# Channel-major output by 64x64 tiles, an earlier bias product, gelu in halves and other homes for W1 and W2 in an eight-core block kernel

## The chip, the cores and the metric

The kernel runs on the 8 cores of one Trainium2 chip: two cores share each of the 4 images, and the cores exchange nothing. The metric is the device time of the slowest core in microseconds (us), as the median of 3 runs. Each core has TensorE (PE; its weight loads are shown apart as PEld), VectorE (DVE), ScalarE (ACT), GpSimd (POOL) and SyncE (SP), which here issues every DMA. Waits between engines are semaphores.

## The reference, cut to what matters

Layer 0 is two 3x3 convolutions with a gate and a causal attention over 4096 tokens, and layer 1 an attention without softmax. What the change touches is the last step, a layer in which 64 experts choose tokens:

```python
logits = einsum('bsd,ed->bse', x, gate_w) + gate_b
probs = softmax(logits, axis=1)                       # over the 4096 tokens
vals, idx = top_k(probs.transpose(0, 2, 1), 8)        # 8 tokens for each expert
pooled = einsum('bked,bke->bed', gathered, topv)
h = gelu(einsum('ebd,edh->ebh', [pooled, 1], weight1))   # 64 x (128+1) x 512, W1 and its bias row
out = einsum('ebh,eho->ebo', [h, 1], weight2)            # 64 x (512+1) x 128, W2 and its bias row
outputs[b, idx] += out * topv                         # scattered back to the tokens
t = t + outputs
```

## The kernel before, in words

Each core computes its whole image up to the experts and 64 of the 128 output channels. All numbers are fp32; on TensorE one fp32 product is recorded as two instructions.

Up to about 321 us the order of the work is set by a planner (`plan`, from tables of costs) that interleaves convolutions and attention on each engine. Behind that the order is written out by hand; this tail is what the change touches. Its stages, with the lines of the profile:

- L888 to L912: the second attention as a product with G, a second layer norm, the turn of the normalised tokens (z2) and the logits, of both halves of the tokens in rows 0 to 63 and 64 to 127.
- L927, "t1": the residual T (128 tokens by 64 channels a piece) is put into PSUM banks 0 to 3 by products with the identity, where the final products later add to it. It signals `t1_ps`.
- L680, `stay_warm(15)`: 15 products of the identity with itself that nobody reads, while DVE chooses each expert's 8 tokens (L1512 to L1565). Four `p_out` signals follow, one for each 512 tokens of p, the chosen probabilities.
- L941 and L950: p is turned, copied by ACT or DVE, and used as weights to pool z2; `pool_ps` counts 4 such products. L963 turns the pooled tokens (`poolt_ps`), DVE copies them into the block matrix pd (L1598, `pd_out`).
- L968: the bias rows of W1 enter PSUM as one product. L975: 16 groups of 4 products with W1, one MB each, in four column strips of 32; `ffn1` counts the groups.
- L1196 gelu on ACT, L981 the turn of h, L1603 its copy on DVE, L992 the products with W2: 2 rounds (k) of 4 chunks (c) by 4 strips (j). In each round the 4 strips wait for one MB of W2 each (`wb_in`).
- L1607, L1611 pick each expert's own output, L1002 places it, L1618 scales it and adds the bias of W2 (oo), L1010 scatters it onto the tokens by products with p, L1623 and L1200 copy the 4 banks, and SP stores each (L659, 256 KB).

W1 is 16 pieces and W2 8 pieces, of 1 MB each. SP issues them in program order and waits in between until a buffer is free. W1 goes to ten slots over the convolutions' buffers (`wa`), 3 more (`late`), both halves of zt and half of T. W2 goes to the other half of T, `left`, `probs`, and five slots of `wa` again, which come free as L975 gets on.

## Time and profile before

| | |
|---|---|
| median of 3 runs | 406.78 us (405.88 to 410.9) |
| the profiled execution | 406.82 us |
| its span, slowest core (core 3) | 404.8 us |
| spans of all cores | 401.1 to 404.8 us |
| PE busy | 356.8 us, 88% |
| DVE busy | 269.7 us, 67% |
| DMA moved | 34.09 MB |

The span is the time from the first to the last instruction of a core; 2.0 us of the profiled execution lie outside it. Times in rows count from the span's start. A matmul's end is modelled, so starts are safer than ends.

### The profile page before, as it was taken

Reading aid. Unit: us, or ns where it says so; the run is one execution under the profiler, and the core shown is the slowest. Engines: PE = TensorE matmul, PEld = TensorE weight load, DVE = VectorE, ACT = ScalarE, POOL = GpSimd, SP = SyncE. Lnnn points to the kernel's source line nnn. Section 1 sums busy time; section 2 is a strip of 40 time slices with the busy share of each in tenths; the row PEclk is TensorE's granted clock in tenths of the full one; section 3 lists DMA queues with packets and bytes.
Section 4 is the critical chain, followed back from the end, with each engine's and each line's share of the span. In section 5 each row is a group of like instructions: output and inputs, shape, how many; then the busy total and the mean of one; then the engine's idle time right before and its main releaser. Section 6 shows DMA issues by size and latency. Waiting matters only on the chain. (4 is left out here: it accounts for less than half of the span.)

```text
span 404.8 us, 6470 instructions; the slowest of 8 cores (401.1 to 404.8 us)
## 1 busy us (share of the span) xinstructions
PE 356.8 (88%) x2398; PEld 260.2 (64%) x2398; DVE 269.7 (67%) x608; ACT 177.9 (44%) x305; POOL 131.5 (32%) x147
## 2 busy tenths in 40 slices
PE   4656798899999999899999979989988868999986
PEld 2456788788988887786775755644634655385225
DVE  4999956584956957857958868979731367482023
ACT  2433416355425344444446536556577216931001
POOL 0464486777863343240230220200210026500000
PEclk9768799999999999999999999999999996999999
DMA  7710111100000000001000009709700091539952
GB/s 167 187 47 2 33 34 32 50 2 2 0 2 2 27 2 26 2 0 28 1 2 26 2 0 309 238 0 300 245 2 0 17 285 48 208 109 319 316 193 104
DMA packets 8031, 34.09 MB, mean 84 GB/s; under 512 B 1344, under 2 KB 1984, under 8 KB 4800
## 3 DMA queue, kind: packets, MB, share of 16 engines
q1 hardware_dynamic: 8000, 33.68, 26.7%
q8 instruction: 19, 0.31, 0.3%
q14 instruction: 12, 0.10, 0.1%
HBM read 32.62 MB, written 1.05 MB: 83 GB/s over the span
## 5 line engine op out<-in xcount | busy, mean ns | idle before, releaser
L1126 ACT ACTIVATE ex<-ps 128x512 f32<-128x512 f32 (+1 forms) x136 | 75.0, 586 | 63.4 <-PE ps L791 47.5
L695 PE MATMUL ps<-cp,w2s 128*128 128x256 f32 (+2 forms) x624 | 94.3, 288 | 4.5 <-issue 2.5
L1345 DVE TENSOR_REDUCE mpart<-ps 128x1 f32<-128x512 f32 (+2 forms) x144 | 86.1, 637 | 17.3 <-PE ps L769 16.8
L695 PEld LDWEIGHTS ps<-cp,w2s 128*128 128x128 f32 x624 | 85.3, 193 | 11.4 <-issue 6.0
L791 PE MATMUL ps<-qm,kst 128*128 128x512 f32 (+2 forms) x144 | 53.4, 400 | 3.7 <-DVE qm L1376 2.9
L769 PE MATMUL ps<-kst,qst 128*128 128x512 f32 (+2 forms) x144 | 56.3, 407 | 0.4 <-ACT ex L1126 0.3
L695 PE MATMUL ps<-xp,w1s 128*128 128x256 f32 (+1 forms) x252 | 40.7, 316 | 8.7 <-DVE xp L1281 7.1
L695 PEld LDWEIGHTS ps<-xp,w1s 128*128 128x128 f32 x252 | 36.7, 213 | 13.9 <-issue 7.9
L818 PE MATMUL ps<-ex,vs 128*17 128x512 f32 (+2 forms) x288 | 38.4, 562 | 3.5 <-ACT ex L1126 3.5
L791 PEld LDWEIGHTS ps<-qm,kst 128*128 128x128 f32 x144 | 26.4, 188 | 17.4 <-ACT ex L1126 8.5
L769 PEld LDWEIGHTS ps<-kst,qst 128*128 128x128 f32 x144 | 26.7, 189 | 16.1 <-ACT ex L1126 6.4
L1655 POOL TENSOR_TENSOR p<-p 128x256 f32<-128x256 f32 x24 | 21.3, 889 | 36.9 <-ACT p L1078 36.9
L1680 POOL TENSOR_SCALAR rs<-mv 128x4 f32<-128x4 f32 x8 | 1.8, 228 | 96.3 <-issue 86.4
L1078 ACT ACTIVATE p<-ps 128x512 f32<-128x512 f32 x24 | 14.3, 595 | 33.4 <-PE ps L695 29.2
L1667 POOL TENSOR_TENSOR c<-p 128x512 f32<-128x512 f32 x8 | 12.2, 1526 | 26.8 <-DVE p L1303 26.8
L1656 POOL TENSOR_TENSOR p<-p 128x256 f32<-128x256 f32 x24 | 19.4, 806 | 0.0
L1303 DVE SCALAR_TENSOR_TENSOR p<-ps,cols,p 128x512 f32<-128x512 f32 x16 | 11.9, 747 | 9.6 <-POOL p L1656 7.4
L408 POOL TENSOR_TENSOR z2t<-T 128x512 f32<-128x512 f32 x7 | 8.1, 1156 | 27.8 <-DVE T L1298 19.9
L1156 ACT ACTIVATE z<-T,rs 128x128 f32<-128x128 f32 x28 | 11.6, 485 | 7.2 <-DVE rs L1505 7.2
L818 PEld LDWEIGHTS ps<-ex,vs 128*17 128x17 f32 x288 | 5.0, 95 | 12.9 <-ACT ex L1126 7.6
L1281 DVE TENSOR_TENSOR xp<-zt,xp 128x1280 fp32r<-128x1280 f32 (+1 forms) x7 | 11.0, 1574 | 3.1 <-ACT xp L1069 3.1
L1384 DVE TENSOR_TENSOR xn<-ps,xn 128x512 f32<-128x512 f32 x8 | 5.5, 684 | 11.0 <-PE ps L843 11.0
(201 smaller groups left out, 602.3 us busy)
## 6 DMA issues: line engine op xcount, KB each, us to landing
wa<-in_f SPq DMA_DIRECT2D x15, 1024.0 KB, 12.0
late<-in_f SPq DMA_DIRECT2D x3, 1024.0 KB, 9.1
xn<-in_x_nat SPq DMA_DIRECT2D x8, 256.0 KB, 3.2
zt<-in_f SPq DMA_DIRECT2D x2, 1024.0 KB, 7.7
T<-in_f SPq DMA_DIRECT2D x2, 1024.0 KB, 8.3
xi<-in_x_cm SPq DMA_DIRECT2D x6, 320.0 KB, 3.0
T<-in_w SPq DMA_DIRECT2D x1, 1152.0 KB, 10.6
left<-in_f SPq DMA_DIRECT2D x1, 1024.0 KB, 8.7
```

The source lines that it names most:

```text
L695: mm = pe.matmul(acc[:, a, dst, :], w[:, wi, dy, form, lo:lo + C], x[:, xi_, src, form, :], start=(m == wi == xi_ == 0), stop=(m >= HALF - ...
L769: mm = pe.matmul(bank[:, 0:w], qst[:, g % 2, 128 * r:128 * r + 128], kst[:, GT * c:GT * c + w], start=True, stop=(c < g))
L791: mm = pe.matmul(bank[:, at:at + w], kst[:, 128 * i:128 * i + 128], qm[:, g % 2, q0:GT], start=True, stop=not diag)
L818: mm = pe.matmul(pvbank[QUAD * q:QUAD * q + VW, q0:GT], vs[:, i, :], e[:, at:at + w], start=(i < 4 and not (g == 0 and i > 0)), stop=(i >= ...
L1078: act.activation(mc, conv_bank((k, g, "sum")), ACT.Copy).then_inc(m_copied.sem, 1)
L1126: act.activation(ex[:, n % ESL, 0:w], ring(("exp", g, u))[:, 0:w], ACT.Exp).then_inc(e_out.sem, 1)
L1156: ins = act.activation(z2[:, 128 * tile:128 * tile + 128], T[:, tile, :], ACT.Identity, bias=rs[:, n % LS, 2, r:r + 1], scale=rs[:, n % LS ...
L1303: ins = dve.scalar_tensor_tensor(out=(sg if k == "c2b" else ya).rearrange("p (n a) -> p a n", a=2), in0=own, scalar=cols[:, col:col + 1], ...
L1345: dve.tensor_reduce(mpart[:, g % 2, r, c:c + 1], ring(st)[:, 0:w], AX.X, ALU.max).then_inc(smax.sem, 1)
L1655: pool_e.tensor_tensor(ms[:, 0:GT // 2], mc[:, 0:GT // 2], mc[:, GT // 2:], ALU.add)
L1656: pool_e.tensor_tensor(ms[:, GT // 2:], mc[:, 0:GT // 2], mc[:, GT // 2:], ALU.subtract).then_inc(m_added.sem, 1)
L1667: pool_e.tensor_tensor(c3[:, GT * g:GT * g + GT], ya, sg, ALU.mult).then_inc(c3_out.sem, 1)
```

## The change

Four edits, all behind 321 us but for a memset of oo that falls away at the start.

1. **Channel-major output.** t1 makes 32 products of a 128x64 piece of T with the identity, in place of 16 of the identity with 128 columns of T: channels now lie on the partitions. oo is one 128x64 tile in place of a block-diagonal one, made in one instruction. The 16 final products of 128 columns become 8 of 512 columns, each on 64 rows and 64 columns of the array; for token group n and half h, `out_rows` says which 64 partitions of bank n they go to.
2. **The bias product of W1** moves from behind the pooling to behind t1, ahead of `stay_warm(15)`, and from bank 4 to bank 7. The turned pooled tokens take bank 4.
3. **gelu, the turn of h and its copy** run in two halves of 256 columns; the products with W2 of the first two chunks wait for the first half alone.
4. **Homes.** `late` has 6 slots, so all 16 pieces of W1 are issued before `lin_ps`. `left` becomes the second half of zt. W2 goes to zt, T (both halves), left, probs, z2 (both halves) and `wa` slot 0, behind `lin_ps`, `t1_ps`, `p_out`, `pool_ps` and the first `ffn1`.

The order on TensorE from the last logits to the first products with W1 (ps is PSUM, con the identity, fb the bias rows, xc constants that place them). Before:

```order
L912 MATMUL ps<-z2t,gws 64x512 x2
L927 MATMUL ps<-T,con 128x128 x16
L680 MATMUL ps<-con 128x128 x15
L941 MATMUL ps<-con,p 128x128 x8
L950 MATMUL ps<-z,z2t 64x128 x8
L941 MATMUL ps<-con,p 128x128 x4
L950 MATMUL ps<-z,z2t 64x128 x8
L941 MATMUL ps<-con,p 128x128 x4
L950 MATMUL ps<-z,z2t 64x128 x16
L963 MATMUL ps<-foldr,pacc 128x64
L968 MATMUL ps<-fb,xc 128x512
L975 MATMUL ps<-wa,pd 32x512 x40
```

and now:

```order
L920 MATMUL ps<-z2t,gws 64x512 x2
L938 MATMUL ps<-con,T 64x128 x32
L945 MATMUL ps<-fb,xc 128x512
L688 MATMUL ps<-con 128x128 x15
L957 MATMUL ps<-con,p 128x128 x8
L966 MATMUL ps<-z,z2t 64x128 x8
L957 MATMUL ps<-con,p 128x128 x4
L966 MATMUL ps<-z,z2t 64x128 x8
L957 MATMUL ps<-con,p 128x128 x4
L966 MATMUL ps<-z,z2t 64x128 x16
L979 MATMUL ps<-foldr,pacc 128x64
L986 MATMUL ps<-wa,pd 32x512 x40
```

The bias product stands eight rows earlier, ahead of the 15 fillers, whose number is the same.

The loads on SP from the small weights of the experts to the first store (in_f is W1 under `late`, and W2 where the line is that of `load_w2`, L616 before and L621 now). Before:

```order
L612 DMA late<-in_f 128x2048 x3
L612 DMA zt<-in_f 128x2048 [waits lin_products]
L612 DMA zt<-in_f 128x2048
L612 DMA T<-in_f 128x2048 [waits t1_products]
L616 DMA T<-in_f 128x2048
L616 DMA left<-in_f 128x2048 [waits p_out]
L616 DMA probs<-in_f 128x2048
L616 DMA wa<-in_f 128x2048 [waits ffn1] x5
L659 DMA out_tokens<-T 128x512 [waits sum_dve]
```

and now:

```order
L617 DMA late<-in_f 128x2048 x6
L621 DMA zt<-in_f 128x2048 [waits lin_products]
L621 DMA T<-in_f 128x2048 [waits t1_products]
L621 DMA T<-in_f 128x2048
L621 DMA zt<-in_f 128x2048 [waits p_out]
L621 DMA probs<-in_f 128x2048
L621 DMA z<-in_f 128x2048 [waits pool_products]
L621 DMA z<-in_f 128x2048
L621 DMA wa<-in_f 128x2048 [waits ffn1]
L667 DMA out_tokens<-T 128x512 [waits sum_dve]
```

Five loads of W2 waited for products with W1; one does now.

The diff, cut to its changed lines with the line beside them:

```diff
@@ -69,7 +69,7 @@
...
 HC = HID // 128
-LATE_SLOTS = 3
+LATE_SLOTS = 6
 CONV_SLOTS = 10
@@ -314,7 +314,7 @@
         keep = ExitStack()
-        zt = sb("zt", [128, TOK], c=keep)
+        zt = sb("zt", [128, TOK + 8], c=keep)
         T = sb("T", [128, TOK // 128, C], c=keep)
@@ -332,7 +332,7 @@
...
         oc = sb("oc", [128, 2, CH], c=keep)
-        oo = sb("oo", [128, 2, CH], c=keep)
+        oo = sb("oo", [128, CH], c=keep)
@@ -364,7 +364,6 @@
...
         z2 = sb("z2", [128, TOK], c=tail)
-        left = sb("left", [128, HT + 8], c=tail)
         probs = sb("probs", [128, HT + 8], c=tail)
@@ -420,13 +419,13 @@
         on_T = T[:, :, :].rearrange("p (s x) c -> p s (x c)", s=2).rearrange("p s (j h) -> p s j h", j=EQ)
-        on_zt = zt[:, :].rearrange("p (s j h) -> p s j h", s=2, j=EQ)
         wa_at = [wa[:, i, :, :] for i in range(CONV_SLOTS)] + [late[:, s, :, :] for s in range(LATE_SLOTS)]
-        wa_at += [on_zt[:, s, :, :] for s in range(2)] + [on_T[:, 0, :, :]]
-        as_w2 = [v.rearrange("p j h -> p (j h)").rearrange("p (c o) -> p c o", c=HC)
-                 for v in [on_T[:, 1, :, :]] + [wa[:, i, :, :] for i in range(2 * EQ - 3)]]
-        wb_at = as_w2[0:1] + [v[:, 0:HT].rearrange("p (c o) -> p c o", c=HC) for v in (left, probs)] + as_w2[1:]
+        left = zt[:, HT:TOK + 8]
+        wb_at = [zt[:, 0:HT], on_T[:, 0, :, :].rearrange("p j h -> p (j h)"), on_T[:, 1, :, :].rearrange("p j h -> p (j h)"),
+                 left[:, 0:HT], probs[:, 0:HT], z2[:, 0:HT], z2[:, HT:TOK], wa[:, 0, :, :].rearrange("p j h -> p (j h)")]
+        wb_at = [v.rearrange("p (c o) -> p c o", c=HC) for v in wb_at]
         om = z2t[:, :, :].rearrange("p a (i o) -> p a i o", o=CH)
@@ -545,6 +544,12 @@
...
+        def out_rows(n, h):
+            at = E * ((h + n) % 2)
+            return slice(at, at + E)
         def pool_tiles(n):
@@ -640,19 +645,22 @@
...
             sp.wait_ge(lin_ps.sem, lin_ps.at(GROUPS - 1))
-            for i in range(CONV_SLOTS + LATE_SLOTS, NI - 1):
-                load_w1(i)
+            load_w2(0)
             sp.wait_ge(t1_ps, 1)
-            load_w1(NI - 1)
-            load_w2(0)
+            load_w2(1)
+            load_w2(2)
             sp.wait_ge(p_out, PAIRS)
-            for i in range(1, 3):
-                load_w2(i)
-            for i in range(3, 2 * EQ):
-                sp.wait_ge(ffn1, i - 2)
-                load_w2(i)
+            load_w2(3)
+            load_w2(4)
+            sp.wait_ge(pool_ps, 4)
+            load_w2(5)
+            load_w2(6)
+            sp.wait_ge(ffn1, 1)
+            load_w2(7)
             for n in range(4):
@@ -924,9 +932,17 @@
             for t in range(TOK // 256):
-                mm = pe.matmul(ps[:, t // 4, 128 * (t % 4):128 * (t % 4) + 128], ident, T[:, t::TOK // 256, 0:CH],
-                               start=(t % 4 == 0), stop=False, skip_group_check=True)
+                n = t // 4
+                for h in range(2):
+                    rows = out_rows(n, h)
+                    mm = pe.matmul(ps[rows, n, 128 * (t % 4):128 * (t % 4) + 128], T[:, TOK // 256 * h + t, 0:CH], ident,
+                                   start=(t % 4 == 0), stop=False, skip_group_check=True)
             mm.then_inc(t1_ps, 1)
+            pe.wait_ge(s_fb, 64)
+            pe.wait_ge(logit_out.sem, logit_out.at(PAIRS - 1))
+            pe.matmul(ps[:, 7, :], xc[0:E, X_SEL:X_SEL + 128], fb1[:, :], start=True, stop=False, skip_group_check=True)
@@ -960,31 +976,28 @@
...
             pe.wait_ge(tot, 1)
-            pe.matmul(ps[:, 7, 0:E], pacc[:, :], foldr[:, :], start=True, stop=True).then_inc(poolt_ps, 1)
-            pe.wait_ge(s_fb, 64)
-            pe.matmul(ps[:, 4, :], xc[0:E, X_SEL:X_SEL + 128], fb1[:, :], start=True, stop=False, skip_group_check=True)
+            pe.matmul(ps[:, 4, 0:E], pacc[:, :], foldr[:, :], start=True, stop=True).then_inc(poolt_ps, 1)
...
                 for j in range(EQ):
-                    mm = pe.matmul(ps[QUAD * j:QUAD * j + QUAD, 4, :], pd[:, EQ * i + j, :], wa_at[i][:, j, :],
+                    mm = pe.matmul(ps[QUAD * j:QUAD * j + QUAD, 7, :], pd[:, EQ * i + j, :], wa_at[i][:, j, :],
                                    start=False, stop=(i == NI - 1), skip_group_check=True)
...
-            pe.wait_ge(gelu, 1)
-            for c in range(HC):
-                mm = pe.transpose(ps[:, 5, 128 * c:128 * c + 128], hs[:, 128 * c:128 * c + 128], ident)
-            mm.then_inc(h_ps, 1)
-            pe.wait_ge(ht_out, 1)
+            for half in range(2):
+                pe.wait_ge(gelu, half + 1)
+                for c in range(HC // 2):
+                    at = HID // 2 * half + 128 * c
+                    mm = pe.transpose(ps[:, 4 + half, 128 * c:128 * c + 128], hs[:, at:at + 128], ident)
+                mm.then_inc(h_ps, 1)
             for k in range(2):
                 for c in range(HC):
+                    if k == 0 and c % (HC // 2) == 0:
+                        pe.wait_ge(ht_out, c // (HC // 2) + 1)
                     for j in range(EQ):
@@ -1004,13 +1017,13 @@
...
-            pe.wait_ge(oo_out, 2)
+            pe.wait_ge(oo_out, 1)
             for n in range(4):
-                for t in range(4 * n, 4 * n + 4):
-                    mm = pe.matmul(ps[:, n, 128 * (t % 4):128 * (t % 4) + 128], p[:, 128 * t:128 * t + 128],
-                                   oo[:, :, :].rearrange("p h c -> p (h c)"), start=False, stop=True,
-                                   skip_group_check=True)
-                mm.then_inc(fin, 1)
+                for h in range(2):
+                    rows = slice(E * h, E * h + E)
+                    mm = pe.matmul(ps[out_rows(n, h), n, :], oo[rows, :], p[rows, GT * n:GT * n + GT], start=False,
+                                   stop=True, skip_group_check=True)
+                    mm.then_inc(fin, 1)
@@ -1193,10 +1206,12 @@
...
             act.wait_ge(ffn1, NI)
-            act.activation(hs[:, :], ps[:, 4, :], ACT.Gelu).then_inc(gelu, 1)
+            for half in range(2):
+                cut = slice(HID // 2 * half, HID // 2 * (half + 1))
+                act.activation(hs[:, cut], ps[:, 7, cut], ACT.Gelu).then_inc(gelu, 1)
             for n in range(1, 4, 2):
-                act.wait_ge(fin, n + 1)
+                act.wait_ge(fin, 2 * (n + 1))
                 act.activation(res[:, GT * n:GT * n + GT], ps[:, n, :], ACT.Copy).then_inc(res_act, 1)
@@ -1207,7 +1222,6 @@
...
             dve.memset(vs[:, :, DV:VW], 1.0)
-            dve.memset(oo[:, :, :], 0.0)
             dve.memset(p[:, HT:HT + 8], BIG).then_inc(s_big, 1)
@@ -1595,12 +1609,14 @@
...
                 at = slice(QUAD * j, QUAD * j + step * (NI - 1) + 1, step)
-                dve.tensor_copy(blocks[:, at], ps[:, 7, NI * j:NI * j + NI]).then_inc(pd_out, 1)
+                dve.tensor_copy(blocks[:, at], ps[:, 4, NI * j:NI * j + NI]).then_inc(pd_out, 1)
...
-            dve.wait_ge(h_ps, 1)
-            dve.tensor_copy(ht[:, :, :].rearrange("p c n -> p (c n)"), ps[:, 5, :]).then_inc(ht_out, 1)
+            for half in range(2):
+                dve.wait_ge(h_ps, half + 1)
+                dve.tensor_copy(ht[:, HC // 2 * half:HC // 2 * (half + 1), :].rearrange("p c n -> p (c n)"),
+                                ps[:, 4 + half, 0:HID // 2]).then_inc(ht_out, 1)
@@ -1613,13 +1629,11 @@
...
             dve.wait_ge(fbr_out, 1)
-            for h in range(2):
-                rows = slice(E * h, E * h + E)
-                dve.scalar_tensor_tensor(out=oo[rows, h, :], in0=ps[rows, 4, 0:CH], scalar=sums[rows, 3:4],
-                                         in1=fbr[rows, :], op0=ALU.mult, op1=ALU.add).then_inc(oo_out, 1)
+            dve.scalar_tensor_tensor(out=oo[:, :], in0=ps[:, 4, 0:CH], scalar=sums[:, 3:4], in1=fbr[:, :], op0=ALU.mult,
+                                     op1=ALU.add).then_inc(oo_out, 1)
             for n in range(0, 4, 2):
-                dve.wait_ge(fin, n + 1)
+                dve.wait_ge(fin, 2 * (n + 1))
                 dve.tensor_copy(res[:, GT * n:GT * n + GT], ps[:, n, :]).then_inc(res_dve, 1)
@@ -1800,6 +1814,7 @@
...
         b, half = divmod(core, CORES // B)
-        tokens = r.results[core]["out_tokens"].reshape(4, 128, 4, 2, CH).transpose(3, 0, 2, 1, 4)
+        tokens = r.results[core]["out_tokens"].reshape(4, 2, CH, GT).transpose(1, 0, 3, 2)
+        tokens = np.stack([tokens[::1, ::2], tokens[::-1, 1::2]], axis=2)
         o[b, :, CH * half:CH * half + CH] = tokens.reshape(TOK, CH)
     return o.reshape(B, IH, IW, C)
```

## Rows read from the trace of the kernel before

**Rows 1.** The chain that ended last, core 3: start, length, what.

```profile
369.20 1.05 PE ps L968 x2
...
374.75 16.50 DMA wa<-in_f
...
391.29 3.63 PE ps L992 x26
...
397.88 3.85 PE ps L1010 x32
```

**Rows 2.** Timeline, t1 to pooling: start, length, engine, line, count, [idle before <- what ended it].

```profile
354.48 3.65 PEld L927 LDWEIGHTS ps<-T,con 128*128 128x128 f32 x32 [0.81 <-issue]
358.05 3.43 PEld L680 LDWEIGHTS ps<-con 128*128 128x128 f32 x30
358.16 3.51 PE L680 MATMUL ps<-con 128*128 128x128 f32 x30
361.84 0.42 PEld L941 LDWEIGHTS ps<-con,p 128*128 128x128 f32 x4 [0.36 <-DVE p L1565]
361.84 1.26 PE L941 MATMUL ps<-con,p 128*128 128x128 f32 x8 [0.17 <-DVE p L1565]
366.41 1.97 PE L950 MATMUL ps<-z,z2t 128*64 128x128 f32 x32
```

**Rows 3.** Timeline, from the pooled tokens to the products with W1.

```profile
368.42 0.29 DVE L1590 COPY pacc<-ps 128x128 f32<-128x128 f32 x1 [1.22 <-PE ps L950]
...
369.31 0.43 DVE L1598 COPY pd<-ps 128x16 f32<-128x16 f32 x4 [0.59 <-PE ps L963]
...
370.18 0.16 PEld L975 LDWEIGHTS ps<-wa,pd 128*32 128x32 f32 x8 [0.76 <-DVE pd L1598]
```

**Rows 4.** Timeline, gelu to the first products with W2, and an earlier ACT row.

```profile
316.38 0.38 ACT L1126 ACTIVATE ex<-ps 128x256 f32<-128x256 f32 x1 [0.59 <-PE ps L794]
...
384.19 0.60 ACT L1196 ACTIVATE hs<-ps 128x512 f32<-128x512 f32 x1 [17.39 <-PE ps L975]
384.84 0.66 PE L981 MATMUL ps<-con,hs 128*128 128x128 f32 x4 [0.72 <-ACT hs L1196]
385.54 0.69 DVE L1603 COPY ht<-ps 128x512 f32<-128x512 f32 x1 [15.65 <-PE ps L981]
386.28 0.62 PE L992 MATMUL ps<-T,ht 128*32 128x512 f32 x1 [0.78 <-DVE ht L1603]
...
386.30 0.62 PE L992 MATMUL ps<-wa,ht 128*32 128x512 f32 x1
...
386.73 0.59 PE L992 MATMUL ps<-T,ht 128*32 128x512 f32 x1
```

**Rows 5.** Timeline, the two rounds with W2, core 3.

```profile
389.99 0.69 DVE L1607 TENSOR_TENSOR z2t<-ps,xc 128x512 f32<-128x512 f32 x1 [3.76 <-PE ps L992]
...
394.95 0.69 DVE L1607 TENSOR_TENSOR z2t<-ps,xc 128x512 f32<-128x512 f32 x1 [3.20 <-PE ps L992]
```

**Rows 6.** The same two rows, core 7 (span 404.3 us).

```profile
389.95 0.69 DVE L1607 TENSOR_TENSOR z2t<-ps,xc 128x512 f32<-128x512 f32 x1 [3.76 <-PE ps L992]
394.45 0.69 DVE L1607 TENSOR_TENSOR z2t<-ps,xc 128x512 f32<-128x512 f32 x1 [2.71 <-PE ps L992]
```

**Rows 7.** Windows: stretch, length, busy of each engine, granted clock, DMA share, GB/s.

```profile
371.50:384.20 12.70, 12.63 (x120) 3.64 (x112) 0.00 (x0) 0.01 (x1) 0.00 (x0) 1.00 1.00 321
400.60:404.00 3.40, 1.12 (x11) 0.93 (x9) 0.69 (x1) 0.60 (x1) 0.00 (x0) 1.00 0.81 307
```

**Rows 8.** Timeline, the end: oo, the first copy, the stores.

```profile
397.23 0.60 DVE L1618 SCALAR_TENSOR_TENSOR oo<-ps,sums,fbr 64x64 f32<-64x64 f32 x2 [0.53 <-PE ps L1002]
...
399.08 0.69 DVE L1623 COPY T<-ps 128x512 f32<-128x512 f32 x1 [1.25 <-PE ps L1010]
399.80 2.92 SPq L659 DMA_DIRECT2D out_tokens<-T  x4
```

**Rows 9.** DMA issues: what, count, size, median us to landing.

```profile
out_tokens<-T SPq DMA_DIRECT2D x4, 256.0 KB, 2.1
```

## The prediction, made before the changed kernel was run

> **What bounds the kernel now.** I read the page first: the diff touches nothing ahead of 321 us but a memset on VectorE, so the first four fifths are taken as they are. Then the chain that ended last, from 368 us on [rows 1]: it runs through the bias product L968 (1.05 us), the products with W1, then 16.50 us named as the DMA of a piece of W2, the second round with W2 from 391.29, and the final products. The DMA's 16.50 us are not lost time, since TensorE worked through most of them; what is lost is read from the timeline. One round with W2 is 8 passes. Its four column strips start together (386.28 to 386.30) and the next pass starts 0.43 us later [rows 4], so a round is 8 x 0.43 = 3.43 us. VectorE's first step behind each round starts at 389.99 and 394.95 [rows 5]: 4.96 us apart, so 1.53 us of the second round were spent waiting for W2. On core 7 the distance is 4.50 [rows 6], a wait of 1.07.
>
> All sums are against the profiled execution: 404.8 us of span and 406.82 us in all, 0.04 above the median of 406.78.
>
> **Edit 4, homes: -1.53.** Before, a MB takes 3.27 us at the 321 GB/s that the full stream shows [rows 7], and nine pieces were issued from 358.4 on, five of them behind products with W1. Now W1 is issued in full before `lin_ps`, and seven pieces are left at 358 us: two behind t1 (landed by about 367.5), two behind `p_out` at 363.7 (by about 374), two behind pooling at about 369 (by about 381), one behind the first W1 group (by about 384.5). The second round needs the last four at about 389, so some 4.5 us are to spare, and the wait goes on every core. Core 3 without its 1.53 spans 403.3, core 7 without its 1.07 spans 403.2: the slowest core stays about the slowest. SP's queue is in program order, but what stands behind each wait is only the next piece, and the stores come last. I cost the traffic that moves ahead of 345 us at nothing: no instruction there waits for it.
>
> **Edit 3, halves: -0.74.** Before, gelu to first product with W2 is 384.19 to 386.28 = 2.09 us: 0.60 gelu, 0.66 turn, 0.69 copy and three handovers of 0.04 to 0.05 [rows 4]. For half the columns: gelu 0.38 (an ACT row of 256 columns from PSUM [rows 4]); two turns 0.41 (four take 0.66 and start 0.125 apart); copy 0.42 (between 0.29 for 128 columns [rows 3] and 0.69 for 512, the slope of the two); handovers 0.14. Sum 1.35, so 0.74 less. The second half runs about 0.4 behind the first, while the first two chunks keep TensorE 4 x 0.43 = 1.7 us: hidden. Bounds: 0.4 (the second half's turn, which stands ahead of the first product in TensorE's queue, is late) and 0.9.
>
> **Edit 2, bias product: +0.65 and -0.37.** What it leaves: pd is filled by four copies from 369.31, the last of which ends at about 369.75, and the products with W1 start at 370.18 [rows 3]. Without L968 in front they could start at about 369.81: -0.37. What it joins: t1, the bias product and the 15 fillers now stand in one TensorE queue ahead of the first turn of p. The fillers' last weight load starts at about 361.29 (first 358.05, 3.43 us, the last 0.19 long), so TensorE could take the turn at about 361.4; p comes at 361.84 [rows 2]. That is the cover: 0.44 us by the weight loads, 0.17 by the idle time that the matmul row shows. The bias product costs 1.05 [rows 1], and the fillers are still 15, so the turn of p starts 1.05 - 0.44 = 0.6 to 1.05 - 0.17 = 0.9 later; I take 0.65, since weight loads go back to back in this stretch. From there to pooling TensorE is busy without a gap that could take it up (32 pool products from 366.41 [rows 2], the copy behind them at 368.42), so all of it arrives. Bounds 0 and 1.05.
>
> **Edit 1, output: -0.28 and -0.60, and t1 at nothing.** t1 is 32 instructions from 354.48 to 358.05 = 3.57 us before. Now 64 with 64 columns, of which two strips can run at once: the pool products have that very shape, 32 of them in 1.97 us with a last one of 0.27 [rows 2], 0.055 each, so 64 x 0.055 = 3.5. oo in one instruction of the two (0.60 together, 397.23 [rows 8]): -0.30 less a little for the last filler, -0.28.
>
> The final products took 3.85 us [rows 1]. Eight of 512 columns, two passes each, are 16 x 0.43 = 6.83 us one by one. They lie on four 64x64 tiles, each rows-half with each columns-half. Column strips do run side by side [rows 4]; no row of this trace has two products on different rows of the array, so that is unpriced, from 1.7 us (four tiles at once) to 6.83 (none). I take four at once, as the strips' queues do not wait for each other. The first bank is then ready at about 0.1 + 0.43 + 0.59 = 1.12 behind the start, as before (399.08 - 397.88 = 1.20), the last at 1.97.
>
> But what ends the span is the stores. Before, four stores of 256 KB are issued from 399.80 to 402.7 [rows 8], the last at 402.39, 4.50 behind the start of the products; it lands 2.1 later [rows 9]: 6.6. The engines move the MB from 400.6 to 404.0 with a share of 0.81 [rows 7], so it is 2.75 us of full DMA. Now the first store is issued at 1.12 + 0.03 + 0.69 = 1.84, as early as before (1.92); its data start 0.8 later (400.6 - 399.80), run 2.75 and land 0.55 after that (402.39 + 2.1 = 404.5 against 403.95): 5.95. So the faster products are worth 6.6 - 5.95 = 0.6 and not the 2 us that they are shorter: the stores' bytes take over. Bounds: 1.45 if the stores overlap as if alone (last issue at 3.05 + 2.1 = 5.15), 0.2 if tiles run in pairs only.
>
> **Sum:** -1.53 - 0.74 + 0.65 - 0.37 - 0.28 - 0.60 = -2.87; 406.82 - 2.87 = **403.9 us**, 0.7% less.
>
> **Rivals.** (a) *One bank, one writer.* Both halves of a token group write bank n, on different partitions. If the two row halves exclude each other there, group 0 is ready one product (0.85) later and the stores begin at 2.71; 0.8 + 2.75 + 0.55 more give 6.8, so the term is +0.2 in place of -0.6: 404.7. For it: no row shows two row halves at once. Against: they are different partitions. The Trainium skill, "TensorEngine Tiling (Array Packing)", section "Restrictions and Gotchas", says that different row tiles cannot access one PSUM bank at the same time; by that rule the two halves would take turns, and the sum would be this rival's. No run here shows it yet.
>
> (b) *Slower than before: the 64x64 tiles run one by one.* The place is the final products; 6.83 us, the last bank ready at 0.1 + 15 x 0.43 + 0.59 = 7.1, its copy (0.60) and store behind it land at 9.85 in place of 6.6: +3.25. The other terms give -2.27, so 406.82 + 0.98 = 407.8. It decides from about 5.6 us of final products on. For it: one by one is what every product on the full array does here. Against: the strips of L992.
>
> (c) *W2 is still waited for*, if the pieces behind pooling land 4.5 us later than worked out, on some core: 405.4. Against: 321 GB/s holds through the whole stretch.
>
> (d) *The edits gain more*: the bias product is hidden after all, or the stores overlap better: 0.65 or 0.85 off, 403.2 or so, and 402.4 with both.
>
> **How the numbers follow.** Forecast 0.55, (a) 0.16, (b) 0.08, (c) 0.06, (d) 0.15. The predicted time is the first. The forecast's own bounds and the scatter between runs (405.88 and 406.78) give 402.9 to 405.2; (a) and (c) and the upper part of (d) bring it to **402.4 to 406.0**, which leaves out (b) and the tails. A measurement of this kernel tells about 2% (8 us) from no change, and no case reaches that: faster by over 2% 0.02, within 2% 0.96, slower by over 2% 0.02.
>
> **What would show it.** Edit 4: VectorE's two steps behind the rounds with W2 stand 3.8 us apart or less on every core, and no wait for a DMA is left. Edit 3: first product with W2 1.35 us behind the start of gelu. Edit 2: the turn of p starts with no idle time in front of it, some 0.6 later against DVE's first part of p; W1 starts right behind pd. Edit 1: the final products span about 2 us, a 512-column pass starts on all four tiles within a few hundredths, and the DMA share is near 1 through the stores. Wrong if the final products take over 4 us, if W2 is waited for, or if the stretch ahead of 354 us moves by more than a few tenths.

## The result, and the profile after

The changed kernel takes 403.56 us (median of 7 runs, 402.91 to 404.84 without the one of 433.84, in which four cores ran at a lower granted clock) beside 406.03 us for the kernel before (median of 7). The ratio is 0.9934, with a 95% interval of 0.9916 to 0.9953: some 2.7 us less by the ratio, and 2.5 by the two medians, where 2.87 was forecast. The forecast was 403.9 us, and the range 402.4 to 406.0 holds the time. The profiled execution took 402.92 us; its cores span 397.7 to 401.0 us, the longest being core 7.

Cores reach the changed part at different times, so the comparison goes by stages, each from one start to the next, worked out for every core of both kernels. Spans are read to a tenth, so a stage that ends with the span is good to some 0.05 us. The table sets the slowest core of before (core 3) beside the slowest of after (core 7):

| stage, from start to start | before, core 3 | after, core 7 | difference | predicted |
|---|---|---|---|---|
| to the first load of W1's bias rows (SP) | 321.35 | 322.25 | +0.90 | 0 |
| to DVE's match, the start of the choice | 37.35 | 35.49 | -1.86 | 0 |
| match to the first turn of p | 3.14 | 3.67 | +0.53 | +0.65 |
| turn of p to pacc (all pool products done) | 6.58 | 6.64 | +0.06 | 0 |
| pacc to the first product with W1 | 1.76 | 1.37 | -0.39 | -0.37 |
| W1 to gelu | 14.01 | 14.01 | 0 | 0 |
| gelu to the first product with W2 | 2.09 | 1.39 | -0.70 | -0.74 |
| first product with W2 to DVE's first step behind it | 3.71 | 3.70 | -0.01 | 0 |
| first to second such step | 4.96 | 3.44 | -1.52 | -1.53 |
| to the first final product | 2.93 | 2.68 | -0.25 | -0.28 |
| final products to the end of the span | 6.92 | 6.36 | -0.56 | -0.60 |

From the match on, where the edits act, it is -2.84 against -2.87 forecast. That holds for this pair of cores: core 3's wait for W2 was among the longer ones. Over all eight cores, match to end is 45.07 to 46.67 us before and 43.24 to 43.34 after, 2.47 less in the mean. The two stages ahead of the match, forecast as unchanged, moved by +0.90 and -1.86 between these two cores; most of that is not the change's, but 0.15 us is, and both are taken up below.

The chain that ended last, core 7 after (start, length, what), answers to [rows 1]:

```profile
357.09 1.05 PE ps L945 x2
358.14 3.54 PE ps L688 x30
361.69 0.45 PE ps L957 x4
...
369.42 13.98 PE ps L986 x128
...
383.86 0.45 PE ps L994 x2
...
384.82 7.12 PE ps L1005 x64
...
394.71 1.96 PE ps L1024 x16
```

In [rows 1] a DMA of W2 is one piece of the chain, with 16.50 us. None is left: both rounds with W2 stand in it as one piece, 64 passes in 7.12 us. VectorE's two steps behind the rounds (to set beside [rows 5]) stand 3.44 us apart:

```profile
388.52 0.69 DVE L1623 TENSOR_TENSOR z2t<-ps,xc 128x512 f32<-128x512 f32 x1 [3.43 <-PE ps L1005]
...
391.96 0.69 DVE L1623 TENSOR_TENSOR z2t<-ps,xc 128x512 f32<-128x512 f32 x1 [1.63 <-PE ps L1005]
```

On this core the last piece of W2 landed at 383.26, where the timetable had about 384.5. The bias product, which stood behind the pooling, now stands in front of the fillers, and is still on the chain, with t1 and the fillers around it.

The choice and the turn of p, core 7 after (start, length, engine, line, count, [idle before <- what ended it]), answer to [rows 2]:

```profile
352.53 0.65 PE L938 MATMUL ps<-con,T 128*64 128x128 f32 x4
353.00 0.59 PE L920 MATMUL ps<-z2t,gws 128*64 128x512 f32 x1
353.43 3.41 PEld L938 LDWEIGHTS ps<-con,T 128*64 128x64 f32 x59 [0.29 <-issue]
357.02 1.12 PE L945 MATMUL ps<-fb,xc 64*128 64x512 f32 x2
358.07 3.42 PEld L688 LDWEIGHTS ps<-con 128*128 128x128 f32 x30 [0.76 <-issue]
361.41 0.91 PEld L957 LDWEIGHTS ps<-con,p 128*128 128x128 f32 x8
```

The turn of p (L957) has no idle time in front of it, where [rows 2] shows 0.36 us of waiting for DVE: it stands behind the fillers now. And the first four passes of t1 (L938) run at 352.53, ahead of the last pass of the logits (L920, 353.00).

From gelu to the products with W2, core 7 after, to set beside [rows 4]:

```profile
383.43 0.66 ACT L1211 ACTIVATE hs<-ps 128x256 f32<-128x256 f32 x2 [17.00 <-PE ps L986]
383.86 0.71 PE L994 MATMUL ps<-con,hs 128*128 128x128 f32 x4 [0.51 <-ACT hs L1211]
384.34 0.76 DVE L1618 COPY ht<-ps 128x256 f32<-128x256 f32 x2 [14.82 <-PE ps L994]
384.82 0.62 PE L1005 MATMUL ps<-zt,ht 128*32 128x512 f32 x1 [0.24 <-DVE ht L1618]
```

383.43 to 384.82 is 1.39 us. The end, core 7 after, in the timeline and in windows (stretch, length, busy of PE, PEld, DVE, ACT and POOL, granted clock, DMA share, GB/s), answers to [rows 8] and [rows 7]:

```profile
394.25 0.28 DVE L1632 SCALAR_TENSOR_TENSOR oo<-ps,sums,fbr 128x64 f32<-128x64 f32 x1 [0.53 <-PE ps L1015]
394.64 1.95 PE L1024 MATMUL ps<-p,oo 64*64 64x512 f32 x16
395.79 0.69 DVE L1637 COPY T<-ps 128x512 f32<-128x512 f32 x1 [1.26 <-PE ps L1024]
396.51 1.81 SPq L667 DMA_DIRECT2D out_tokens<-T  x4
```

```profile
396.50:397.40 0.90, 0.08 (x4) 0.00 (x0) 0.69 (x1) 0.60 (x1) 0.00 (x0) 1.00 0.07 27
397.40:400.00 2.60, 0.00 (x0) 0.00 (x0) 0.00 (x0) 0.00 (x0) 0.00 (x0) 1.00 1.02 380
```

The final products take 1.95 us in place of 3.85, and the first store is issued 1.87 us behind their start, as before (1.92). From 397.40 to 400.00 nothing but the DMA engines works, and they are full: that stretch is the bytes of the output.

### The profile page after: what moved, and what is told of

It reads as the page before. It is cut to its first block and busy times, and to the rows that moved or that the text cites. A ratio compares the mean times of both kernels' runs of the same rounds, so it can differ in the third digit from the quotient of the medians.

```text
span 401.0 us, 6503 instructions; the slowest of 8 cores (397.7 to 401.0 us)
## 1 busy us (share of the span) xinstructions
PE 351.2 (88%) x2414; PEld 255.4 (64%) x2414; DVE 270.8 (68%) x607; ACT 178.0 (44%) x306; POOL 131.8 (33%) x147
## 3 DMA queue, kind: packets, MB, share of 16 engines
HBM read 32.62 MB, written 1.05 MB: 84 GB/s over the span
## 5 line engine op out<-in xcount | busy, mean ns | idle before, releaser
L703 PE MATMUL ps<-cp,w2s 128*128 128x256 f32 (+2 forms) x624 | 92.9, 285 | 3.6 <-DVE p L1317 2.1
L703 PEld LDWEIGHTS ps<-cp,w2s 128*128 128x128 f32 x624 | 83.8, 189 | 10.5 <-issue 5.1
L703 PEld LDWEIGHTS ps<-xp,w1s 128*128 128x128 f32 x252 | 36.8, 213 | 16.4 <-issue 9.6
```

What stands on the lines that cost most here:

```text
L703: mm = pe.matmul(acc[:, a, dst, :], w[:, wi, dy, form, lo:lo + C], x[:, xi_, src, form, :], start=(m == wi == xi_ == 0), stop=(m >= HALF - ...
```

## The experiments

In each of the first four kernels one edit stands alone on the kernel before. Their stages decide, since a median of the slowest core also holds what the cores did ahead of the edits. Beside the stages stands the mean span of a core over all executions, of the cores whose granted clock was above 0.96 in the mean: 402.19 us for the kernel before (244 spans).

### The homes alone

```diff
-LATE_SLOTS = 3
+LATE_SLOTS = 6
-            for i in range(3, 2 * EQ):
-                sp.wait_ge(ffn1, i - 2)
-                load_w2(i)
+            sp.wait_ge(ffn1, 1)
+            load_w2(7)
...
```

with the other lines of edit 4 (the views and the waits ahead of these).

> The kernel before with edit 4 alone (late in 6 slots, left inside zt, the new homes and waits of W2). Theory: the wait for W2 in the second round was worth 1.53 us on the slowest core and goes on every core: VectorE's two steps behind the rounds with W2 stand 3.8 us apart or less, no wait for a DMA is left, and the time falls by about 1.5 us. Rival (the wait goes because TensorE comes later with the other edits, not because W2 comes earlier): a wait of 0.5 us or more is left on some core and the time falls by less than 1 us.

Measured: 404.77 us, ratio 0.9968 (0.9948 to 0.9987). The two steps of DVE behind the rounds stand 3.43 or 3.44 us apart on all eight cores, where the kernel before shows 3.82 to 5.34. So the homes take the wait away, on every core, and 0.32% of 405.9 is 1.3 us, near to the 1.5 expected; the mean span falls by 1.20, to 400.99 us (76 spans). How much there is to take depends on the core: in the profiled execution of the kernel before the wait was 0.39 to 1.91 us, a mean of 1.09.

### The output alone

```diff
-                for t in range(4 * n, 4 * n + 4):
-                    mm = pe.matmul(ps[:, n, 128 * (t % 4):128 * (t % 4) + 128], p[:, 128 * t:128 * t + 128],
+                for h in range(2):
+                    rows = slice(E * h, E * h + E)
+                    mm = pe.matmul(ps[out_rows(n, h), n, :], oo[rows, :], p[rows, GT * n:GT * n + GT], start=False,
...
```

with t1, oo and the waits for `fin`.

> The kernel before with edit 1 alone (channel-major t1, one oo tile, 8 final products on 64x64 tiles). Theory: final products take about 2 us in place of 3.85, but from their start to the end of the span only 0.6 us go, because the four stores then follow each other without a gap; oo starts the products 0.28 earlier; t1 stays within 0.1 us. Time: -0.9 us. Rival (the products' length decides): the end comes 1.5 to 1.9 us nearer to their start, time -2 us.

Measured: 406.21 us, ratio 1.0004 (0.9981 to 1.0027): in the time the expectation missed. In the stages it held: oo to the final products 2.67 to 2.68 us on every core (2.93 to 2.94 before), final products to the end 6.31 to 6.40 (6.92 to 7.10). The second round with W2 stands 3.74 to 6.87 us behind the first in the profiled execution, where it was 3.82 to 5.34 before: 4.58 against 4.52 in the mean, so the wait is not longer but less even, and the two cores with the longest spans (404.1 and 403.7) are the two that waited most. The spans of all ten executions agree: the mean one is 401.44 us (80 spans), 0.75 less than before (standard error 0.25), but the slowest core of an execution stands 2.8 us above its mean core where it stood 1.9 above before. So the edit's gain reaches the mean core, and the metric, the slowest core, does not show it; why the wait became less even is not shown. The chain on core 1 (span 403.7, the second longest):

```profile
372.82 18.12 DMA wa<-in_f
390.94 0.04 issue
390.98 3.63 PE ps L1001 x26
```

and the windows of the same core, in which the last bytes of W2 trickle in:

```profile
384.00:388.00 4.00, 3.94 (x38) 1.25 (x38) 0.24 (x2) 0.00 (x0) 0.00 (x0) 1.00 0.89 317
388.00:392.00 4.00, 1.57 (x18) 0.42 (x16) 1.47 (x2) 0.00 (x0) 0.00 (x0) 1.00 0.09 31
```

The DMA engines are nearly full to 388 (a share of 0.89), and TensorE starts the second round at 390.98, 0.04 us behind the landing (372.82 + 18.12 = 390.94). Whether homes and output add up is tried below.

Two things ahead of the final products changed as well. From the logits' last loads to the fillers it is 351.26 to 355.76 = 4.50 us on core 1, where the kernel before has 4.57 (353.48 to 358.05 [rows 2]), so t1 is 0.07 shorter:

```profile
351.26 0.13 PEld L918 LDWEIGHTS ps<-z2t,gws 128*64 128x64 f32 x1 [0.76 <-ACT z2t L1175]
...
355.76 3.42 PEld L686 LDWEIGHTS ps<-con 128*128 128x128 f32 x30 [0.17 <-issue]
```

And from the first load of W1's bias rows to the match it is 35.49 to 35.53 us on all eight cores. The kernels without this edit (before, homes, bias, halves) have 22 cores without the long stretch that the layer norm's clock causes (see the fillers in the layer norm), and all 22 show 35.63 to 35.71, those too whose granted clock was 1.00 throughout. So some 0.15 us there come with this edit. They arise at one step of VectorE in the layer norm, here on core 4 of the kernel before (345.55, 22.78 us behind that load at 322.77) and on core 0 with the edit (342.42, 22.48 behind 319.94):

```profile
345.55 0.16 DVE L1505 SCALAR_TENSOR_TENSOR rs<-mv,rs 128x4 f32<-128x4 f32 x1 [0.45 <-POOL rs L1709]
342.42 0.16 DVE L1513 SCALAR_TENSOR_TENSOR rs<-mv,rs 128x4 f32<-128x4 f32 x1
```

In VectorE's program the edit leaves out one instruction ahead of there, the memset of oo; whether that is the cause is not shown.

### The bias product alone

```diff
             mm.then_inc(t1_ps, 1)
+            pe.wait_ge(s_fb, 64)
+            pe.wait_ge(logit_out.sem, logit_out.at(PAIRS - 1))
+            pe.matmul(ps[:, 7, :], xc[0:E, X_SEL:X_SEL + 128], fb1[:, :], start=True, stop=False, skip_group_check=True)
             stay_warm(WARM)
```

and its removal behind L963, with banks 4 and 7 exchanged.

> The kernel before with edit 2 alone (bias product ahead of the 15 fillers). Theory: it is on the path there: the first turn of p starts 0.6 to 0.7 us later behind the start of DVE's match step (before: 361.84 - 358.70 = 3.14 us, now about 3.75), and the products with W1 start 0.37 us sooner behind the copy of the pooled tokens (1.76 us before, 1.39 now): net +0.3 us, slower. Rival (it is hidden beside the selection, as a job beside other work should be): the turn of p keeps its 3.14 us and the time falls by 0.4 us.

Measured: 406.78 us, ratio 1.0021 (1.0009 to 1.0033), slower as forecast. Match to turn of p is 3.95 us on every core (+0.81), turn to pacc 6.64 (+0.06), pacc to W1 1.37 (-0.39): +0.48 in sum, which the interval of the time (0.4 to 1.3 us) holds. Its rows on core 6, behind the last loads of the logits in the kernel before (core 3):

```profile
353.48 0.19 PEld L912 LDWEIGHTS ps<-z2t,gws 128*64 128x64 f32 x2 [0.76 <-ACT z2t L1166]
...
354.04 0.19 PEld L912 LDWEIGHTS ps<-z2t,gws 128*64 128x64 f32 x2 [0.76 <-ACT z2t L1168]
355.04 3.65 PEld L927 LDWEIGHTS ps<-T,con 128*128 128x128 f32 x32 [0.81 <-issue]
358.81 0.29 PEld L933 LDWEIGHTS ps<-fb,xc 64*128 64x128 f32 x2
359.86 3.42 PEld L680 LDWEIGHTS ps<-con 128*128 128x128 f32 x30 [0.76 <-issue]
```

t1 to the bias product is 3.77 us where t1 to the fillers was 3.57 [rows 2], and the product itself takes 358.81 to 359.86 = 1.05: together 1.25, less the 0.44 of cover that the prediction counted = 0.81. So the cover was right, and 0.20 us at the passage from t1 to the bias product was not in the sum. From the logits' last loads it is 354.04 to 358.81 = 4.77 to the bias product, where it was 353.48 to 358.05 = 4.57 to the fillers.

### gelu and the turn of h in halves alone

```diff
+            for half in range(2):
+                pe.wait_ge(gelu, half + 1)
+                for c in range(HC // 2):
+                    at = HID // 2 * half + 128 * c
+                    mm = pe.transpose(ps[:, 5 + 2 * half, 128 * c:128 * c + 128], hs[:, at:at + 128], ident)
+                mm.then_inc(h_ps, 1)
...
```

with gelu and the copy in the same halves.

> The kernel before with edit 3 alone (gelu, turn and copy in halves; the two turned halves in banks 5 and 7). Theory: start of gelu to first product with W2 falls from 2.09 to about 1.39 us. But TensorE comes 0.7 us earlier to a W2 that lands when it lands, so on cores that wait for W2 all of it goes into a longer wait: VectorE's two steps behind the rounds stand 5.6 us apart in place of 4.96 on a core like the slowest one, and the time falls by 0 to 0.3 us. Rival (each term stands for itself): -0.7 us.

Measured: 406.13 us, ratio 1.001 (0.9993 to 1.0026). gelu to W2 is 1.39 us on every core (2.09 before), and first to second step 4.48 to 6.49, a mean of 5.45 against 4.52 before. The first round came 0.70 earlier, and the second waited for W2 all the same: the gain went into the wait. The mean span is 402.20 us (76 spans), as before.

### Output and halves, each with the homes

The kernels are edits 1 and 4, and edits 3 and 4, on the kernel before.

> The kernel before with edits 1 and 4 alone: the homes of W1 and W2, and the channel-major output; the bias product, gelu and the turn of h are as before. Alone, the output moved its stages by -0.84 us and the median not at all, the wait for W2 having grown on the slowest cores. Theory (the wait for W2 took up what the output gave): with the homes the second round with W2 stands 3.43 us behind the first on every core, and the output's stages keep their -0.84, so the ratio is the homes' 0.9968 less 0.84 in 406, 0.9947, within 0.993 to 0.9965. Rival (the output's gain in its stages is paid for elsewhere on the core, or the stores' end is not what the time measures): the stages move as said but the ratio stays at the homes' 0.9968 or above.

> The kernel before with edits 3 and 4 alone: the homes, and gelu and the turn of h in halves (the turned halves in banks 5 and 7). Alone, the halves brought the first product with W2 0.70 us nearer to gelu and the median did not move, the wait for W2 being longer by more than that. Theory (W2's arrival decided when the second round ended, not the first product): with the homes the rounds stand 3.43 us apart on every core and gelu to the first product stays at 1.39, so the ratio is 0.9968 less 0.70 in 406, 0.9951, within 0.993 to 0.997. Rival (the halves cost elsewhere what they give): the ratio stays at 0.9968 or above although both stages are as said.

In these two runs and in the two with both sets of fillers below, TensorE's granted clock stood at 0.81 from 332 to 334 us on, on some or all of the cores, and the kernel before took 414.0 us there; so stages are read on cores at full clock, and times as ratios. In the profiled execution of homes and output, cores 0 to 5 are at full clock: first to second step 3.43 or 3.44, to the final products 2.67 or 2.68, to the end 6.30 to 6.44, so both gains stand in one core's sum. The ratio, 0.998 (0.995 to 1.001), is above what the theory expected and does not tell it from the rival (0.9968 or above).

In the profiled execution of homes and halves every core is at the lower clock: the rounds stand 4.20 or 4.21 us apart on all eight, which is the round itself at that clock (3.43 / 0.81 = 4.23), with no wait in it, and gelu to W2 is 1.44. The ratio is 0.9938 (0.9905 to 0.9971), beside 0.9951 expected; its interval holds the rival's 0.9968 too.

The spans of the cores at full clock tell more. Over all executions there, the kernel before has a mean of 402.45 us (60 spans), homes and output 400.35 (24), homes and halves 400.41 (20): 2.1 and 2.0 us less, with standard errors of some 0.3 and 0.4. The homes alone gave 1.20, so with 0.75 for the output, or 0.70 for the halves, some 1.95 and 1.9 were to be expected. That both gains add to that of the homes once the wait is gone is so shown by the stages, and borne out by the spans, for the output more clearly than for the halves; the time of the slowest core, mostly one at the lower clock there, does not show it by itself.

### Two tiles at a time in the final products

```diff
         def out_rows(n, h):
-            at = E * ((h + n) % 2)
+            at = E * h
...
```

Half h of the rows now always goes to half h of the columns, so two of the four tiles are used, and products of two banks no longer find a free one; the two of one bank still do, on different rows of the array.

> The changed kernel with out_rows always E*h, so that the 8 final products use two of the four 64x64 tiles, the two on the diagonal; each pair still writes one bank. Theory (tiles are queues of their own, and two row halves may write one bank at once on different partitions): the two products of a pair start together, the four pairs follow each other 0.86 us apart, the products take 3.4 + 0.6 = about 3.7 us by the row (1.95 in the changed kernel), the first store is issued as early (1.87 us) and the last about 4.3 us behind the first product, so the span ends 6.4 to 6.5 us behind it, near to the 6.36 of the changed kernel. Rival (one writer to a bank): the products of a pair take turns, the products take about 7 us and the end comes at 9 us or more.

Measured: 403.73 us in one execution, too few to judge the time; the stages are read. The timeline of core 4, whose PEld rows show how the tiles were loaded:

```profile
395.10 3.65 PE L1024 MATMUL ps<-p,oo 64*64 64x512 f32 x16
395.58 0.14 PEld L1024 LDWEIGHTS ps<-p,oo 64*64 64x64 f32 x2 [0.29 <-issue]
396.01 0.14 PEld L1024 LDWEIGHTS ps<-p,oo 64*64 64x64 f32 x2 [0.29 <-issue]
...
```

Two loads come every 0.43 us, and 16 passes take 3.65 us; one after the other they would take 16 x 0.43 = 6.9. So the two products of one bank run together: rival (a), one bank one writer, is refuted, and (b), tile by tile, with it. The Trainium skill, "TensorEngine Tiling (Array Packing)", section "Restrictions and Gotchas", has it that different row tiles cannot access one PSUM bank at the same time; this trace does not agree for two row tiles that write different partitions of the bank.

The end came later than expected: final products to the end of the span 6.72 to 6.83 us on the eight cores, not 6.4 to 6.5. The stores are now issued as each bank gets ready, 397.0 to 399.4, and the share of the DMA engines falls to 0.60 between them:

```profile
398.80:399.30 0.50, 0.00 (x0) 0.00 (x0) 0.00 (x0) 0.48 (x1) 0.00 (x0) 1.00 0.95 361
399.30:399.80 0.50, 0.00 (x0) 0.00 (x0) 0.00 (x0) 0.12 (x1) 0.00 (x0) 1.00 0.60 225
399.80:400.30 0.50, 0.00 (x0) 0.00 (x0) 0.00 (x0) 0.00 (x0) 0.00 (x0) 1.00 0.88 320
```

So of the products' 1.7 us between two and four tiles (3.65 and 1.95), 0.4 reach the end: the bytes of the stores hide the rest.

### The first stores in halves

```diff
+            for cut in range(2):
+                for n in range(2):
+                    a = GT // 2 * cut
+                    sp.wait_ge((res_dve, res_act)[n], cut + 1)
+                    sp.dma_start(out[n, :, a:a + GT // 2], res[:, GT * n + a:GT * n + a + GT // 2]).then_inc(out_st, 16)
+            for n in range(2, 4):
...
```

with the copies of banks 0 and 1 in halves.

> The changed kernel with the first two of the four output banks copied and stored in halves (six stores, four of 128 KB and two of 256 KB). Theory: the end is set by the stores' bytes counted from the first store; half a bank is copied 0.27 us sooner, so the first store is issued 1.60 in place of 1.87 us behind the first final product and the span ends 0.2 to 0.3 us sooner behind that product (6.36 us now, 6.1 then). Rival (the last store's own issue and landing decide): 6.36 us or more, since the last copies are not sooner and SP issues two stores more.

Measured: 403.84 us, ratio 0.9918 (0.9893 to 0.9944); the end got worse, 6.65 to 6.85 us on the eight cores, where the changed kernel shows 6.31 to 6.44. The first store is 0.27 earlier (1.60), but on core 2 the stores stand so:

```profile
396.81 1.81 SPq L668 DMA_DIRECT2D out_tokens<-T  x4
...
398.67 0.94 SPq L672 DMA_DIRECT2D out_tokens<-T  x2
```

```profile
397.80:398.30 0.50, 0.00 (x0) 0.00 (x0) 0.11 (x1) 0.10 (x1) 0.00 (x0) 1.00 0.83 273
398.30:398.80 0.50, 0.00 (x0) 0.00 (x0) 0.00 (x0) 0.00 (x0) 0.00 (x0) 1.00 0.79 262
398.80:399.30 0.50, 0.00 (x0) 0.00 (x0) 0.00 (x0) 0.00 (x0) 0.00 (x0) 1.00 0.81 266
```

SP issues a store every 0.47 us, back to back; 128 KB in 0.47 us is 280 GB/s, and 262 to 273 is what the windows show, against 380 in the changed kernel. The copies had ended by 397.91, while SP went on issuing without a gap to 399.6, so with half stores SP's issue was the limit.

### Fewer fillers behind the bias product

```diff
-        WARM_START, WARM_Z, WARM, WARM_OUT = 4, 20, 15, 5
+        WARM_START, WARM_Z, WARM, WARM_OUT = 4, 20, 10, 5
```

> The changed kernel with 10 fillers (stay_warm) in place of 15 behind the bias product. Theory: the bias product and the 15 fillers stand in front of the first turn of p, which is ready earlier; five products fewer are 1.15 us less in that queue, so the turn of p starts about 3.13 us behind DVE's match step (3.67 in the changed kernel, 3.14 in the kernel before), everything behind it comes 0.53 us earlier, and TensorE's clock stays at its upper level. Rival (p itself is late in the changed kernel, or TensorE slows down without the fillers): the turn of p stays at 3.67 us, or the granted clock falls in the pooling.

Measured: 402.96 us, ratio 0.99 (0.9868 to 0.9932). On every core match to turn of p is 3.14 us and turn to pacc 6.58 or 6.59, as in the kernel before, while pacc to W1 stays at 1.37. On core 2:

```profile
358.53 2.31 PEld L688 LDWEIGHTS ps<-con 128*128 128x128 f32 x20 [0.76 <-issue]
361.33 0.42 PEld L957 LDWEIGHTS ps<-con,p 128*128 128x128 f32 x4 [0.50 <-DVE p L1579]
```

The turn waits for DVE's p again. The granted clock is 1.00 from 350 to 380 us on all eight cores, so the five fillers fewer cost no clock here. By the stages the changed kernel with 10 fillers is worth 0.58 us more; the intervals of the two ratios (0.99 and 0.9934) overlap.

### Fillers in the layer norm

```diff
+                if n == 0:
+                    stay_warm(8)
                 if n < GROUPS:
                     turn_z2(n)
```

> The changed kernel with 8 products of the identity more (1.84 us), put into the gap of 2.2 us in which TensorE waits for the first turn of z2 in the second layer norm. In the traces so far the stretch from the end of the attention to the match step is 35.5 us on some cores, and 37.4 to 37.7 on others, where the granted clock fell to half right behind that gap. Theory: the gap lets the clock fall; with it filled every core takes 35.5 us or less, and the slowest core gains up to 2 us in the executions in which it was one of the slow ones (median -0.5 to -2 us). Rival (the clock falls there whatever TensorE does, by chance): some core still shows 37 us or more.

Measured: 402.89 us, ratio 0.9899 (0.9874 to 0.9924). From the first load of W1's bias rows to the match it is 35.48 to 35.51 us on all eight cores; in the changed kernel one core of eight shows 37.70. What comes without the fillers shows in TensorE's rows and windows on core 4 of the changed kernel (37.70):

```profile
332.65 0.65 PE L910 MATMUL ps<-con,z 128*128 128x128 f32 x4 [2.19 <-ACT z L1169]
```

```profile
332.00:334.00 2.00, 1.35 (x12) 1.36 (x12) 1.67 (x11) 0.96 (x3) 1.33 (x3) 0.99 1.01 332
334.00:336.00 2.00, 0.95 (x5) 0.67 (x5) 1.93 (x12) 2.00 (x6) 1.70 (x3) 0.50 1.00 328
...
338.00:340.00 2.00, 2.00 (x9) 1.73 (x9) 0.67 (x4) 1.53 (x4) 1.70 (x3) 0.50 1.00 311
340.00:342.00 2.00, 2.00 (x8) 0.99 (x7) 1.55 (x9) 0.60 (x1) 0.56 (x3) 0.80 0.99 344
```

and on core 5 with the fillers:

```profile
338.00:340.00 2.00, 0.86 (x9) 0.67 (x8) 1.90 (x11) 1.77 (x5) 1.26 (x2) 1.00 0.99 299
340.00:342.00 2.00, 2.00 (x10) 1.02 (x11) 1.81 (x10) 1.99 (x5) 1.89 (x3) 1.00 0.91 303
```

TensorE waits 2.19 us for the first normalised tokens; behind it the granted clock falls to 0.50 (1.2 GHz) for some 6 us, and the core loses 2.2 us. All eight cores of the changed kernel wait 2.19 us there, but not on all of them does the clock fall, and of those on which it does only core 4 loses more than 0.1 us. With the gap filled the wait is 0.40 us, and the clock is at 1.00 (2.4 GHz) from 326 to 350 us on all eight cores, while in the changed kernel four cores of eight show 0.86 to 0.93 over that stretch.

### Both sets of fillers

The changed kernel with 10 fillers behind the bias product and 8 in the layer norm, in two runs of the same kernel.

> The changed kernel with 10 fillers behind the bias product in place of 15, and 8 fillers ahead of the first turn of z2 in the second layer norm; no store is cut. Theory (each filler change acts where it stood alone, and neither needs the other): DVE's choice to the turn of p 3.14 us on every core, as with 10 fillers alone (3.67 in the changed kernel); from t_out to the choice 35.5 us on every core, as with the 8 fillers alone, where some cores of the changed kernel show 37.5 to 37.7; so the slowest core's time is some 0.5 us under the changed kernel, and up to 1.2 us where a core with the long stretch was the slowest: a ratio to the kernel before of 0.988 to 0.992. Rival (the clock decides for itself, whatever the fillers: that every core was at 35.5 with the 8 fillers was chance): one core or more shows over 37 us again, and the ratio is that of 10 fillers alone (0.990) or above.

> The changed kernel with 10 fillers behind the bias product and 8 ahead of the first turn of z2, once more: in the first run of it TensorE's granted clock stood at 0.82 through the whole tail, on every core. Theory: at the full clock the choice to the turn of p is 3.14 us and t_out to the choice 35.5 on every core, and the ratio to the kernel before is 0.988 to 0.992. Rival (the clock of the layer norm decides for itself): a core shows over 37 us again from t_out to the choice, and the ratio is 0.990 or above.

The first run fell whole into the lower clock (0.81), with a median of 410.79 us beside 414.0 for the kernel before. First load to match was 36.8 us on all eight cores, while in homes and halves, at that clock too, it was 38.7 on three of eight. The second gave 409.88 us beside 414.06, ratio 0.9892 (0.9852 to 0.9931); its cores 2 to 5 ran at full clock, with 3.14 us from match to turn and 35.48 to 35.52 from load to match. So both stages hold together. The kernel is 1.1% under the kernel before; that it beats either set of fillers alone (0.99, 0.9899) or the changed kernel (0.9934, 0.9916 to 0.9953), the intervals do not tell.

Whether the layer norm's clock is settled by the fillers stays a little open: 12 cores with them at full clock never showed the long stretch, while without them 19 of 78 did; but it comes by execution, since the output alone showed it on no core.

## Why the prediction was right, and where it was not

**Homes**: -1.53 forecast, -1.52 measured on the pair of cores in the table, and no wait for W2 on any core, as the timetable of landings had it (rival (c) did not come). That the figure came out to a hundredth is luck of the pair: the wait that went was 0.39 to 1.91 us by core, and the edit alone moved the median by 1.3. **Halves**: -0.74 and -0.70; each half's steps came out within some hundredths of the slopes that the rows gave. **Pooled tokens to W1**: -0.37 and -0.39. **oo**: -0.28 and -0.25.

**The bias product** was the term that was mis-sized: +0.65 forecast, and +0.53 measured to the turn of p, +0.59 to pacc. Alone, the edit shows +0.81, with the 0.20 of the passage from t1 that was not in the sum. The changed kernel does not pay them: from the logits' last loads to the bias product it is 352.52 to 357.02 = 4.50 us, the same 4.50 as to the fillers with the output alone, where t1 has the same 64-column tiles, and 0.07 less than the 4.57 before. What is left is 1.05 less 0.44 of cover less 0.07: 0.54. The prediction had both parts in its own rows, 0.6 by the weight loads and 3.5 against 3.57 for t1, but rounded the one up to 0.65 and put t1 at nothing. Why the passage costs 0.20 behind t1 on the full array is not shown. Rival (d) had the product hidden; behind 15 fillers it is not, and with 10 it is.

**The final products and the stores**: 1.97 us forecast, 1.95 measured; -0.60 at the end forecast, -0.56 measured. The step that carried it, that the bytes of the stores take over and the 1.9 us of faster products are worth 0.6 and no more, is what the full DMA windows after show, and two tiles at a time gives the slope between: there the end is 0.2 nearer than before, the prediction's bound for tiles in pairs. In both sums the end itself was too early, 5.95 against 6.36 measured and 6.6 against 6.92, so some 0.4 of the end stands in neither; only the difference came out.

**Wrong**: the first four fifths "taken as they are". The stretch ahead of 354 us did move by more than a few tenths between the slowest cores. Three things are in it. The start of the first load scatters (319.39 to 322.77 us by core before, 318.94 to 322.25 after). The granted clock in the layer norm makes load to match some 2 us longer on some cores, 37.3 to 37.7, and which cores get that changes between executions of either kernel: core 3 of before had it, core 7 of after did not. And 0.15 us less is the output edit's, 35.5 in place of 35.65 at full clock, a term that the prediction put at nothing. That the profiled spans differ by 3.8 us is so the 2.84 from the match on and 0.96 from ahead of it. The prediction took such a move as a sign of being wrong; most of it is scatter that both kernels show, and the part that is the edit's is small.

Also wrong was the expectation for the output alone, -0.9 us: with the wait for W2 in place the mean core gained 0.75 us and the median did not move.

## What to carry to other kernels

Where several stages in a row gain, look for a wait between them that is set by a transfer: ahead of it a gain is swallowed (the halves: 0.70 us in the stage, none in the mean span), and behind it a gain reaches the mean core (the output: 0.75 us) but can hide from the slowest one in the wait's scatter, until the wait is gone. A product moved beside another engine's work is only free if the filler that stood there gives up its place; count the fillers with it. Here 5 of the 15 could go without loss. And compare cores by stages from a common event, not by spans, where the clock ahead of the change differs by core.

## What was not expected of the hardware

- Two products on different row halves of the array wrote one PSUM bank at once, to different partitions: in pairs 16 passes of 512 columns took 3.65 us, where one by one they would take 6.9, and 1.95 us on four tiles.
- Passes on a 64-column tile ran ahead of a pass that stands before them in TensorE's queue: four passes of t1 at 352.53, the logits' last (64 columns too) at 353.00.
- A wait of 2.19 us on TensorE was followed by the clock at 0.50 on some cores and not on others of the same execution; eight products in that gap, with 0.40 us of waiting left, kept it at 1.00 on all eight cores of one execution.
- Stores of 128 KB, issued by SP every 0.47 us, moved at 262 to 273 GB/s; stores of 256 KB, issued at the same pace, at 380.
- A bias product on 64 rows started 0.20 us later behind products on the full array than fillers did, and no later behind products on 64-column tiles.
- Some cores held a granted clock of 0.81 from 332 to 334 us to the end, and there W1 to gelu took 17.08 us in place of 14.01.
